# Convolution stage: another order of the rounds and the depthwise taps on TensorE, ScalarE and VectorE

### Which function is being tuned?

```python
logits = conv1x1(x, w_mask) + b_mask
mask = (logits >= 0)
mask_dilate = maxpool3x3(mask)
s = sigmoid(mean(x, (2, 3)) @ w_sal.T + b_sal)       # one score per hidden channel and image
vector = (s >= top_k(s, 72)[-1])                     # keeps 72 of 144 channels of an image
h = relu(bn1(conv1x1(x, w_pw1))) * mask_dilate * vector
h = relu(bnd(dwconv3x3(h, w_dw))) * mask * vector
return x + bn2(conv1x1(h, w_pw2)) * mask
```

### What was edited?

The rounds of group 1 move from before and inside block 0's taps into the middle of block 0's and of block 1's taps, two each; all four rounds of group 2 (blocks 4 and 5) move behind block 1's taps. ScalarE's order follows, and the activations of blocks 2 and 3 come later in it. VectorE makes the mask comparisons 1 and 2 after two taps of block 2, and comparison 3 after seven taps of block 3.

```diff
--- before.py
+++ after.py
@@ -63,7 +63,7 @@
 PE_BLOCKS, DVE_BLOCKS, DVE_GROUP = (0, 1, 4, 5, 6, 7, 8), (2, 3), 1
 H1_BUFFER = {0: 0, 1: 1, 4: 2, 5: 3, 6: 0, 7: 1, 8: 2}
 REPLACES = {6: 0, 7: 1, 8: 4}
-RELU2_ORDER = (0, 1, 2, 4, 5, 3, 6, 7, 8)
+RELU2_ORDER = (0, 1, 4, 2, 5, 6, 3, 7, 8)
 CROWS = CR + 2
 BND, STACKED, TAP0, BN1 = P, P + 1, P + 1 + Q, P + 1 + Q + len(TAPS)
 MIX = BN1 + 1
@@ -735,28 +735,26 @@
                         pe.wait_ge(gathered, copied(r, name, quad))
                     for k in range(ROUNDS):
                         pw1(r, 0, k)
-                pw1(r, 1, 0)
-                pw1(r, 1, 1)
                 if r == 0:
                     pe.wait_ge(place_ready, 4)
                     pe.wait_ge(gathered, copied(0, "far", 0))
                 taps(r, 0, 0)
-                pw1(r, 1, 2)
-                pw1(r, 1, 3)
+                pw1(r, 1, 0)
+                pw1(r, 1, 1)
                 taps(r, 0, 1)
                 if r == 0:
-                    evacuated(0, 1, 3)
+                    evacuated(0, 1, 1)
                     gather_w1(0, 1, 0)
                     gather_near(1, 0)
                     gather_far(1, 0)
                 taps(r, 1, 0)
                 if r == 0:
                     pe.wait_ge(gathered, copied(0, "far", 1))
-                pw1(r, 2, 0)
-                pw1(r, 2, 1)
+                pw1(r, 1, 2)
+                pw1(r, 1, 3)
                 taps(r, 1, 1)
-                pw1(r, 2, 2)
-                pw1(r, 2, 3)
+                for k in range(ROUNDS):
+                    pw1(r, 2, k)
                 if r == 0:
                     evacuated(0, 2, 2)
                     overflow()
@@ -1058,23 +1056,25 @@
                     relu1(r, 0, 1)
                 relu1(r, 0, 2)
                 relu1(r, 0, 3)
-                for k in range(ROUNDS):
-                    relu1(r, 1, k)
+                relu1(r, 1, 0)
+                relu1(r, 1, 1)
                 relu2(r, 0)
                 if r == 0:
                     act.wait_ge(gather_mm, gather_number(0, "far", 1))
                     w1_gathered(0, 1, 0)
                     near_gathered(0, 1, 0)
                     far_gathered(0, 1, 0)
+                relu1(r, 1, 2)
+                relu1(r, 1, 3)
                 relu1(r, 2, 0)
+                relu2(r, 1)
                 relu1(r, 2, 1)
                 relu1(r, 2, 2)
                 relu1(r, 2, 3)
-                relu2(r, 1)
-                relu2(r, 2)
                 if r == 0:
                     rest_gathered(0, 0, 0)
                 relu2(r, 4)
+                relu2(r, 2)
                 if r == 0:
                     rest_gathered(0, 1, 2)
                 relu1(r, 3, 0)
@@ -1082,12 +1082,12 @@
                 relu1(r, 3, 2)
                 relu2(r, 5)
                 relu1(r, 3, 3)
-                relu2(r, 3)
                 relu1(r, 4, 0)
                 relu1(r, 4, 1)
                 relu1(r, 4, 2)
                 relu2(r, 6)
                 relu1(r, 4, 3)
+                relu2(r, 3)
                 later_copies(r, 0, 0, 0)
                 relu2(r, 7)
                 later_copies(r, 0, 1, 0)
@@ -1344,13 +1344,15 @@
                     nc.vector.tensor_reduce(overs, over, AX.X, ALU.add).then_inc(over_ready, 1)
                     dve.wait_ge(borders_zero, 4)
                     dve.wait_ge(gathered, copied(0, "far", 0))
-                    taps(0, 2)
+                    taps(0, 2, range(0, 2))
                     mask_out(1, 0)
                     dve.wait_ge(over_mm, 1)
                     nc.vector.tensor_copy(flag[:, :], psum[0:1, 0, BANK - 1:BANK]).then_inc(flag_ready, 1)
                     mask_out(2, 2)
-                    taps(0, 3)
+                    taps(0, 2, range(2, len(TAPS)))
+                    taps(0, 3, range(0, 7))
                     mask_out(3, 0)
+                    taps(0, 3, range(7, len(TAPS)))
                     mask_out(4, 0)
                     mask_out(5, 2)
                     mask_out(6, 0)
```

### Where does the old version spend its time?

One profiled execution on the slowest core, in us unless ns is written; L12 is line 12 of the kernel. 1 busy time (PEld: TensorE's weight loads), 2 busy tenths in 40 slices (PEclk: granted clock), 3 DMA queues, 4 the chain that ended last, 5 costly groups with the idle time before them and its releaser, 6 DMA issues. The chain is left out here.

```text
span 443.2 us, 16049 instructions
## 1 busy us (share of the span) xinstructions
PE 405.1 (91%) x7134; PEld 247.5 (56%) x7134; DVE 260.9 (59%) x491; ACT 257.6 (58%) x461; POOL 125.1 (28%) x106
## 2 busy tenths in 40 slices
PE   5986999999999999999997988998899999988980
PEld 3434666766666776777664532326568466444550
DVE  0443777877877877777882341365426999113534
ACT  3986567777666667767754996891524443450100
POOL 3202444565445345445340000001100915200000
PEclk9998999999999999999999996896859999999996
DMA  8400000000000000000000000000000000000224
GB/s 342 191 0 1 2 4 3 1 3 3 3 4 3 3 1 3 4 3 2 3 3 1 1 0 1 0 1 2 1 1 4 3 4 5 3 1 3 65 52 112
DMA packets 1511, 9.37 MB, mean 21 GB/s; under 512 B 288, under 2 KB 288, under 8 KB 1184
## 3 DMA queue, kind: packets, MB, share of 16 engines
q1 hardware_dynamic: 1440, 8.32, 5.5%
HBM read 5.91 MB, written 2.41 MB: 19 GB/s over the span
## 5 line engine op out<-in xcount | busy, mean ns | idle before, releaser
L1416 POOL TENSOR_TENSOR arena<-arena 128x588 f32<-128x588 f32 x64 | 75.0, 1172 | 121.5 <-DVE arena L1143 121.4
L877 ACT ACTIVATE arena<-arena 128x588 f32<-128x588 f32 x64 | 44.5, 695 | 32.6 <-POOL arena L1416 32.6
L645 PE MATMUL psum<-xn_h,dwork 32*32 32x392 f32 x2016 | 62.3, 512 | 0.8 <-ACT xn_h L1016 0.7
L1141 DVE TENSOR_TENSOR arena<-psum,early 128x588 f32<-128x588 f32 x64 | 49.1, 767 | 20.6 <-PE psum L392 19.6
L884 ACT ACTIVATE arena<-psum 98x588 f32<-98x588 f32 x64 | 41.9, 655 | 28.7 <-PE psum L403 28.7
L403 PE MATMUL psum<-early,arena 128*98 128x128 f32 x384 | 55.0, 279 | 2.0 <-ACT arena L884 1.9
L1143 DVE TENSOR_REDUCE arena<-arena 128x12 f32<-128x588 f32 x64 | 49.0, 766 | 2.2
L645 PEld LDWEIGHTS psum<-xn_h,dwork 32*32 32x32 f32 x2016 | 38.0, 104 | 19.5 <-issue 8.5
L392 PE MATMUL psum<-arena 64*49 64x147 f32 x1024 | 46.6, 297 | 2.4 <-DVE arena L1141 2.4
L403 PEld LDWEIGHTS psum<-early,arena 128*98 128x98 f32 x384 | 39.2, 127 | 16.0 <-issue 13.1
L392 PEld LDWEIGHTS psum<-arena 64*49 64x49 f32 x1024 | 28.0, 121 | 22.8 <-issue 17.5
(11 more groups left out here) (134 smaller groups left out, 611.1 us busy)
## 6 DMA issues: line engine op xcount, KB each, us to landing
out<-x SPq DMA_DIRECT2D x16, 147.0 KB
late<-late_in SPq DMA_DIRECT2D x1, 1836.5 KB, 13.9
x<-x_in SPq DMA_DIRECT2D x2, 784.0 KB, 5.6
x<-x_in SPq DMA_DIRECT2D x1, 1568.0 KB, 10.0
early<-early_in SPq DMA_DIRECT2D x1, 538.0 KB, 5.3
early<-early_in SPq DMA_DIRECT2D x1, 256.5 KB, 2.8
```

The costliest lines, as they stand in the source:

```text
L645: mm = nc.tensor.matmul(psum[Q * c:Q * (c + 1), 4 + 2 * (quarter % 2) + quarter // 2, 0:CC], diag[number % 2][rows, Q * j:Q * (j + 1)], h1 ...
L877: nc.scalar.activation(score[p], score[p], ACT.Exp).then_inc(p_ready, 1)
L1141: nc.vector.tensor_tensor(score[p].rearrange("p (b n) -> p b n", b=2), psum[:, 0:2, 0:UC // 2], rel, ALU.add).then_inc(s_biased, 1)
L1416: nc.gpsimd.tensor_tensor(v, v, top, ALU.subtract).then_inc(s_shifted, 1)
```

### What were the times without the change?

| what | us |
|---|---|
| median of three runs | 447.78 (445.28 to 449.03) |
| the profiled execution's own time, and its span | 445.11, 443.2 |
| TensorE, VectorE, ScalarE busy over the span | 405.1, 260.9, 257.6 |
| TensorE busy in 330 to 340, 340 to 350, 350 to 360, 360 to 370 us | 10.00, 10.00, 9.41, 10.00 |
| VectorE busy in 340 to 350, 360 to 370, 370 to 380, 380 to 390 us | 10.00, 10.00, 7.76, 1.03 |
| TensorE's granted clock in 318 to 320, 322 to 330, 330 to 332, 332 to 334 us | 1.00, 0.50, 0.89, 1.00 |

### What did the forecast say?

TensorE was taken to bound 323 to 400 us. Losses of 3.5 us before block 4's taps and 3 us before block 6's rounds, summed as 6.5 to 7, plus 1 us for the clock, gave 455.5 us, range 450 to 461.

### Faster or slower?

Slower: a run takes 2.5% more time than it did.

The changed kernel takes 459.63 us in the median, before 447.76 us: a ratio of 1.0251, 95% interval 1.0208 to 1.0294, which is 11.2 us. The profiled execution took 458.54 us, its span is 456.6 us (before 443.2).

A forecast was written before the change was run, and what follows sets the result against it.

The forecast's parts named there:

- Rounds of blocks 4 and 5 behind the taps: Before block 4's taps: ScalarE's uncovered evacuation chain makes them start near 361 us instead of 357.3, 3.5 us lost.
- 1 us for the clock: New gaps at 352 to 358 us may halve TensorE's clock, partly hidden in the second wait; 1 us added.
- the way to no slowdown: Block 0's taps start 2 us sooner, the clock rises sooner, ScalarE's chain is mostly covered: 447 us; within 1% had 0.15.
- VectorE's taps late, then stopped for the comparisons: VectorE's taps start near 348.5 us, wait from 353 to near 359.5; block 6's rounds start near 380: another 3 us lost.
- Later waits should just be met: After block 6's rounds start, no further loss was counted; mask 3 was to come near 393 us.
- Clock in the second wait: Part of the cost of a halved clock at 352 to 358 us would hide in the wait before block 6's rounds.

### Why was the prediction right in direction and 4 us low?

The forecast was a slowdown to 455.5 us (450 to 461); the kernel took 459.63 us. By the ratios it lost 11.2 us, and the forecast had 7.7. The main cause is two changes of order, about equal in weight, and the forecast named both. The first is the rounds of blocks 4 and 5, now behind block 1's taps: moved there alone, they made the kernel before 1.48% slower (454.62 us); with those rounds alone put back among the taps, the changed kernel was 1.15% slower than before (453.27 us) in place of 2.51%. The second is what stayed in that run: VectorE's taps of block 2 are late, and with them block 2's activation, the copies of the rest weights behind it, and GpSimd's diagonal for block 6.

- *Rounds of blocks 4 and 5 behind the taps, 3.5 us, and 1 us for the clock.* The mechanism was right: rounds 2 and 3 waited 1.75 and 1.81 us for ScalarE, with block 1's activation in the middle of its chain. The stretch up to block 4's taps lost 4.9 us. The terms of the 3.5 us reach only 360.1 us, a loss of 2.8, not the 361 us that was written; that slip lay, by luck, on the side of the measured loss. The clock was mis-sized: it was 0.64 at 356 to 360 us and 0.51 at 360 to 364, and the two masks (the matmuls for the logits that VectorE compares) alone took 5.12 in place of 2.90 us, 2.2 us more. Against that stands the sooner start of block 0's taps, as the way to no slowdown had it, but it was far from enough: with the rounds put back, the stretch from there to block 4's taps was 1.3 us shorter than before.
- *VectorE's taps late, then stopped for the comparisons, 3 us.* Right, and well sized: VectorE stopped for 7.90 us after two taps, block 2's activation and the rest copies came late, TensorE waited 3.00 us ahead of block 6's rounds, and that stretch lost 3.07 us. With the copies ahead of the activation this wait was gone, and the kernel was 1.93% slower than before (456.12 us) in place of 2.51%. It is the stop that set the end of block 2's taps, and not their late start: VectorE stood still until mask 1 was there at 362.46 us, so a sooner start would only have made the stop longer.
- *Later waits should just be met.* This step failed. Comparison 3 did come when forecast (393.3 us, less the 2.27 us that are not the change's), but from block 6's rounds to its taps another 3.2 us were lost, which is nearly all that the forecast lacks. GpSimd needed 13.0 us to build block 6's diagonal, an operation of 0.67 us, because VectorE ran multiply-adds back to back in that time; block 6's taps waited 2.44 us for it. The prediction looked at VectorE's comparison and left GpSimd out, though the trace of before showed one such operation of 12.91 us and one of 8.14 us, each while VectorE was in its taps. With VectorE made to pause for it, the diagonal took 0.67 us and 2.0 us came back.
- *Clock in the second wait.* The forecast had part of the clock's cost hidden there. Part of that last loss shows as block 5's last taps at lower clock (5.86 in place of 4.53 us), but it was not on the path: with extra matmuls that kept the clock up there, block 6's taps started only 0.4 us sooner, and the wait for GpSimd was 3.95 us.

What stays open: what would have kept the clock up at 356 us. Extra matmuls that filled TensorE's time did not. The masks ran in 2.90 us again when the rounds were put back among the taps, but no run gave back the clock's share alone. Nor was it tried what the comparisons cost at their new place, with all else as changed, or how much of the first loss is block 1's activation within ScalarE's chain.

### What carries over to other kernels?

Rounds through a pair of buffers need other work of the same engine between them, as long as the evacuation takes; put behind that work, they lay the whole evacuation chain open, and whatever follows them, here the masks that VectorE waited for, is late too: 6.2 us in this kernel, counted from block 0's taps. When an engine's work is moved in time, follow all that hangs on it (here an activation that stood ahead of a copy, a comparison, and another engine's access to memory), and carry a loss through each, since removing one of several shows the next: with the wait of 3.0 us removed, 2.0 us came back by the trace and another wait of 3.1 us stood in its place; with the wait of 2.4 us removed, 2.0 us came back and the next was 1.2 us. In the trace before, look for operations whose time varies widely (here 0.67 and 12.91 us): what runs beside the long ones is the collision that a new order can put on the path.

### What did the runs show of the hardware?

A GpSimd multiply of 128x288 float32 in SBUF took 0.67 us by itself, but 12.91 us before and 13.04 us in the changed kernel when it was issued while VectorE ran `scalar_tensor_tensor` on two SBUF operands back to back: it ended only about 0.5 us after VectorE's last one. In the changed kernel 24 separate VectorE instructions of 0.54 us did not let it in between. During VectorE's plain multiply by a scalar per partition, one SBUF operand, it ran at its own 0.67 us, and one that had started first delayed VectorE's first multiply-adds instead (2.43 us for four, against 2.16 at their usual 0.54). Not every such meeting was long. With the rounds of blocks 4 and 5 put back among the taps, one that started during the third of four multiply-adds took 0.73 us, and the four took 2.64 us; what decides between the two outcomes is open:

```profile
351.39 2.64 DVE L1301 SCALAR_TENSOR_TENSOR arena<-xn_h,dwork,arena 128x392 f32<-128x392 f32 x4
...
352.88 0.73 POOL L1487 TENSOR_TENSOR dwork<-late,dwork 128x288 f32<-128x288 f32 x1 [3.00 <-PE psum L645]
```

The Trainium skill, "SBUF — State Buffer", section "SBUF: two separate sides", says that VectorE and GpSimd share one pair of ports, held for a whole instruction by whichever starts first, and that a VectorE operation with two SBUF inputs takes it against a GpSimd operation that reads SBUF. The traces here agree that the two collide: 13.04 us beside such operations, 0.67 us without them. The wait of 13.04 us lasted through a run of 24 instructions, not one.

TensorE's granted clock fell from 1.00 (2.4 GHz) at 352 to 356 us to a mean of 0.55 (0.50 is 1.2 GHz) at 356 to 360 us in the run with extra matmuls, although matmuls were recorded in all of these 8 us; a busy TensorE in the profile was not enough to keep the clock.
